# A table by node, put and fetched by indirect DMA, replaced by a join of two sorted lists

### Which function is being tuned?

```python
deg  = segment_sum(ones, src, num_segments=n)
dinv = where(deg > 0, 1.0 / sqrt(maximum(deg, 1.0)), 0.0)
coef = (dinv[src] * dinv[dst])[:, None]
out  = relu(segment_sum((node_states @ kernel)[dst] * coef, src, num_segments=n) + bias)
```

### Which lines change?

The table, its puts and its fetches go. `transform_sums0` now ends with a preparation: the key of each target, and a table in SBUF of the differences from row to row of keys and of degree and place. A class `Join` works in rounds of four tiles, 49 in all. In each, TensorE spreads the targets over the partitions, VectorE compares them with the first key of each partition (pick), TensorE multiplies the marks with the three parts of the table (393 columns), ScalarE copies the keys out of PSUM, and VectorE picks the equal key's value (choose). 24 rounds run in `weigh`, and 25 in `finish`, one for each group. After the rounds `finish` works out place and degree factor.

```diff
+    def begin_join(self):
+
+        self.join_tables = self.ctx.enter_context(ExitStack())
+
+        def sb(name, shape, dt=F32):
+            return self.join_tables.enter_context(self.nc.sbuf_tensor(name, shape, dt))
+
+        self.dst_key, self.row_key = sb("dst_key", [P, T]), sb("row_key", [P, 1])
+        self.tail_steps, self.line_key = sb("tail_steps", [P, 3, COLUMNS], BF16), sb("line_key", [TH, 2, 2, P], BF16)
+        self.rank, self.joined = sb("rank", [P, T]), sb("joined", [P, T])
...
-def put_nodes(m, pool, g, s_put):
-    for t in range(g * G, (g + 1) * G):
-        pool.indirect_dma_start(m.node_table, bass.IndirectOffsetOnAxis(ap=m.tail_idx[BY_SRC][:, t:t + 1], axis=0),
-                                m.node_src[:, t, :], None, bounds_check=N - 1, oob_is_err=False).then_inc(s_put, 16)
-def get_nodes(m, pool, s_got):
-    for t in range(T):
-        pool.indirect_dma_start(m.node_dst[:, t, :], None, m.node_table,
-                                bass.IndirectOffsetOnAxis(ap=m.dst_idx[BY_SRC][:, t:t + 1], axis=0)).then_inc(s_got, 16)
-    pool.wait_ge(s_got, 16 * T)
+class Join:
+    def __init__(self, nc, m, ctx, rounds, name, room=None):
+        def sb(nm, shape, dt=F32):
+            return ctx.enter_context(nc.sbuf_tensor(name + nm, shape, dt))
+        def psum(nm):
+            return ctx.enter_context(nc.psum_tensor(name + nm, [P, 512], F32))
...
+    def look_up(self, pe):
+        m, matmul = self.m, self.nc.tensor.matmul
+        def look(n):
+            pe.wait_ge(self.s_picks, n + 1)
+            for k in range(FOUND_TILES):
+                j = n * FOUND_TILES + k
+                if j >= 2:
+                    pe.wait_ge(self.s_found, j - 1)
+                for part in range(3):
+                    last = matmul(self.candidates[j % 2][:, 0:COLUMNS], self.picks[n % 2][:, k * P:(k + 1) * P], m.tail_steps[:, part, :],
+                                  start=part == 0, stop=part == 2)
+                last.then_inc(self.s_candidates, 1)
+        for n, r in enumerate(self.rounds):
+            if n >= 2:
+                pe.wait_ge(self.s_picks, n - 1)
+            for k in range(FOUND_TILES):
+                b, q = divmod(r * FOUND_TILES + k, TH)
+                row = m.ident_half[0:TH, q:q + 1].to_broadcast([TH, P])
+                for part in (0, 1):
+                    last = matmul(self.spread[n % 2][:, k * P:(k + 1) * P], row, m.line_key[:, part, b, :], start=part == 0, stop=part == 1)
+            last.then_inc(self.s_spread, 1)
+            if n >= 1:
+                look(n - 1)
+        look(len(self.rounds) - 1)
+    def keep(self, act, n):
+        if n not in range(len(self.rounds)):
+            return
+        if n >= 1:
+            act.wait_ge(self.s_rank, n)
+        for k in range(FOUND_TILES):
+            j = n * FOUND_TILES + k
+            act.wait_ge(self.s_candidates, j + 1)
+            if n >= 1:
+                act.wait_ge(self.s_found, j - FOUND_TILES + 1)
+            self.nc.scalar.activation(self.kept[:, k, :], self.candidates[j % 2][:, 0:1 + T], ACT.Copy).then_inc(self.s_kept, 1)
+        act.wait_ge(self.s_kept, (n + 1) * FOUND_TILES)
+        r = self.rounds[n]
+        self.nc.scalar.activation(self.m.rank[:, r * FOUND_TILES:(r + 1) * FOUND_TILES], self.kept[:, :, 0], ACT.Copy).then_inc(self.s_rank, 1)
+    def pick(self, dve, n):
+        if n < len(self.rounds):
+            dve.wait_ge(self.s_spread, n + 1)
+            self.nc.vector.tensor_scalar(self.picks[n % 2][:, :], self.spread[n % 2][:, :], self.m.row_key[:, 0:1], None,
+                                         ALU.is_ge).then_inc(self.s_picks, 1)
+    def choose(self, dve, n, k):
+        if n not in range(len(self.rounds)):
+            return
+        j = n * FOUND_TILES + k
+        t = self.rounds[n] * FOUND_TILES + k
+        dve.wait_ge(self.s_kept, j + 1)
+        if j >= 2:
+            dve.wait_ge(self.s_found, j - 1)
+        self.nc.vector.scalar_tensor_tensor(self.chosen[j % 2], self.kept[:, k, 1:1 + T], self.m.dst_key[:, t:t + 1],
+                                            self.candidates[j % 2][:, 1 + T:COLUMNS], ALU.is_equal, ALU.mult,
+                                            accum_out=self.m.joined[:, t:t + 1]).then_inc(self.s_found, 1)
+    def finish(self, eng):
+        eng.wait_ge(self.s_found, len(self.rounds) * FOUND_TILES)
+        eng.wait_ge(self.s_rank, len(self.rounds))
...
+            pe.wait_ge(s_uts, NG)
+            pe.wait_ge(s_key, 1)
+            for b in (0, 1):
+                last = nc.tensor.transpose(ut[1][0:TH, 512 + b * P:512 + (b + 1) * P], m.dst_key[:, b * TH:(b + 1) * TH], m.ident[:, :])
+            last.then_inc(s_lines, 1)
+            pe.wait_ge(s_planes, 1)
+            for n in range(3):
+                last = nc.tensor.matmul(ut[n // 2][:, n % 2 * 512:n % 2 * 512 + COLUMNS], between_rows[:, :], planes[:, n, :], start=True, stop=True)
+            last.then_inc(s_steps, 1)
...
+            prep = Steps(dve, s_prep)
+            prep.link(v.tensor_copy(key[:, :], m.dst_idx[BY_SRC][:, :]))
+            prep.link(v.tensor_scalar(flag[:, :], key[:, :], float(HALF), 2.0, ALU.is_ge, ALU.mult))
...
+            v.tensor_scalar(m.dst_key[:, :], key[:, :], float(KEY_SHIFT - CODE), None, ALU.add).then_inc(s_key, 1)
+            code, tail = m.code[BY_SRC][:, 1:T + 1], m.tail[BY_SRC][:, :, 0]
...
+            prep.inc(v.tensor_copy(m.row_key[:, 0:1], key[:, 0:1]))
+            dve.wait_ge(s_numbers, 2)
+            prep.inc(v.scalar_tensor_tensor(table[:, 1:1 + T], key[:, :], float(KEY_SHIFT), tail, ALU.add, ALU.mult))
+            prep.link(v.tensor_tensor(flag[:, :], numbers[:, :], tail, ALU.mult))
+            prep.link(v.scalar_tensor_tensor(table[:, 1 + T:COLUMNS], m.tail_degree[:, :], 256.0, flag[:, :], ALU.mult, ALU.add))
+            prep.link(v.tensor_copy(table_i[:, :], table[:, :]))
+            for n in range(3):
+                prep.inc(v.tensor_scalar(planes_i[:, n, :], table_i[:, :], 255 << 8 * n, None, ALU.bitwise_and))
+            prep.wait()
+            v.tensor_copy(planes[:, :, :], planes_i[:, :, :]).then_inc(s_planes, 1)
+            dve.wait_ge(s_lines, 1)
...
+            prep.inc(v.tensor_copy(m.line_key[:, 1, :, :], line_low[:, :, :]))
+            prep.inc(v.tensor_scalar(m.line_key[:, 0, :, :], line_high[:, :, :], float(-KEY_SHIFT), None, ALU.add))
+            dve.wait_ge(s_steps, 1)
+            for n in range(3):
+                prep.inc(v.tensor_copy(m.tail_steps[:, n, :], ut[n // 2][:, n % 2 * 512:n % 2 * 512 + COLUMNS]))
+            prep.wait()
...
                     gather(pool, hg[slot], m.h0_table, m.src_idx[o], g, s_hg[slot])
-                    put_nodes(m, pool, g, s_put)
             every_turn(body)
-            pool.wait_ge(s_put, 16 * T)
...
-    s_got = m.lasting_sem("nodes_got")
+    join = Join(nc, m, ctx, range(0, JOIN_FIRST), name + "join_", rooms[0:2])
...
-    @block.gpsimd
-    def _(pool):
-        get_nodes(m, pool, s_got)
...
+                join.pick(dve, g)
...
-                steps.link(v.tensor_tensor(out, row, s, ALU.mult))
+                steps.inc(v.tensor_tensor(out, row, s, ALU.mult))
                 for k in range(G):
+                    if k < FOUND_TILES:
+                        join.choose(dve, g - 1, k)
+                    steps.wait()
...
+        join.finish(dve)
...
+            join.keep(act, g - 1)
...
+        join.look_up(pe)
...
+        join = Join(nc, m, ctx, range(JOIN_FIRST, FOUND_ROUNDS), name + "join_")
...
+        @block.tensor
+        def _(pe):
+            join.look_up(pe)
+        @block.scalar
+        def _(act):
+            for n in range(len(join.rounds)):
+                join.keep(act, n)
+            act.wait_ge(s_degree, 1)
+            nc.scalar.activation(root[:, :], at_least[:, :], ACT.Sqrt).then_inc(s_root, 1)
...
+                    join.pick(dve, g)
+                    steps.inc(v.tensor_tensor(tmp[:, :, :], m.carry[:, :, :].to_broadcast([P, G, D]),
                                                m.first[o][:, group(i, slot), :].to_broadcast([P, G, D]), ALU.mult))
-                    steps.link(v.tensor_tensor(tmp[:, :, :], tmp[:, :, :], m.rows[:, group(i, slot), :], ALU.add))
+                    join.choose(dve, g - 1, 0)
+                    steps.wait()
+                    steps.inc(v.tensor_tensor(tmp[:, :, :], tmp[:, :, :], m.rows[:, group(i, slot), :], ALU.add))
+                    join.choose(dve, g - 1, 1)
+                    steps.wait()
                     if heads > 1:
                         split = tmp[:, :, :].rearrange("p g (h c) -> p (g h) c", c=width)
                         per_head = total[:, group(i, slot), :].rearrange("p g h -> p (g h)").unsqueeze(2).to_broadcast([P, G * heads, width])
                     else:
                         split, per_head = tmp[:, :, :], total[:, group(i, slot), :].to_broadcast([P, G, D])
```

(130 more changed lines are left out.)

19 lines of the change are left out of this document (9 added, 10 removed).

### Where does the old version spend its time?

The page is one execution under the profiler, slowest core; times in us unless marked ns, Lnnn a source line. Parts: engine busy times, 40 slices in busy tenths (PEclk is TensorE's granted clock), DMA queues, the critical chain, the costliest instruction groups (busy, mean ns, idle before and its releaser), DMA issues. The chain is left out here.

```text
span 3659.7 us, 31935 instructions
## 1 busy us (share of the span) xinstructions
PE 1467.6 (40%) x6906; PEld 1063.0 (29%) x6906; DVE 2478.9 (68%) x7109; ACT 1040.4 (28%) x1913; POOL 2571.6 (70%) x2382
## 2 busy tenths in 40 slices
PE   0154002666000045555500000029964767775763
PEld 0033002554000044554500000016642434443653
DVE  6677887553876767777688266637647999995542
ACT  0000333221000044444411000014425777774000
POOL 6672775777788777777577767767737777770676
PEclk9998556887555566666755555555556888887555
DMA  8392442111777532333166022224435454440232
GB/s 349 108 385 56 109 103 63 40 38 39 265 272 268 189 100 87 98 98 101 51 216 223 1 79 86 81 76 151 149 98 113 104 118 107 106 119 22 90 95 72
DMA packets 182687, 450.49 MB, mean 123 GB/s; under 512 B 54336, under 2 KB 84549, under 8 KB 182578
## 3 DMA queue, kind: packets, MB, share of 16 engines
q1 hardware_dynamic: 90568, 247.27, 19.8%
q0 software_dynamic: 75264, 124.63, 14.4%
q10 hardware_dynamic: 16746, 77.48, 5.4%
HBM read 221.05 MB, written 232.72 MB: 124 GB/s over the span
## 5 line engine op out<-in xcount | busy, mean ns | idle before, releaser
L794 POOL DMA_INDIRECT out_x<-f_row,tail_idx x392 | 416.6, 1063 | 244.7 <-issue 118.7
L786 POOL DMA_INDIRECT dense_xd<-in_x,dst_idx x196 | 264.8, 1351 | 76.6 <-issue 59.8
L794 POOL DMA_INDIRECT h_table<-t_d,tail_idx x196 | 226.0, 1153 | 92.0 <-issue 57.5
L1428 PE MATMUL at_turned<-ident,at_h 128*128 128x128 f32 x392 | 95.4, 419 | 465.1 <-ACT at_h L1394 412.7
L934 POOL DMA_INDIRECT node_dst<-node_table,dst_idx x196 | 213.2, 1088 | 94.6 <-issue 62.3
L927 POOL DMA_INDIRECT node_table<-node_src,tail_idx x196 | 233.9, 1193 | 59.7 <-issue 59.7
L2086 PE MATMUL kan_val<-kan_cube,w_kan 128*128 128x512 f32 (+1 forms) x672 | 274.7, 567 | 0.0
L786 POOL DMA_INDIRECT kan_ys<-out_x,src_idx x196 | 228.9, 1168 | 59.8 <-issue 59.1
L786 POOL DMA_INDIRECT l_got<-wide_rows,edge_no x196 | 185.1, 944 | 115.3 <-issue 59.1
L1897 POOL DMA_INDIRECT kan_hd<-d_rows,node_dst x196 | 222.2, 1134 | 60.0 <-issue 60.0
L786 POOL DMA_INDIRECT l_yd<-out_x,dst_idx x196 | 193.1, 985 | 69.3 <-issue 59.4
(11 more groups left out here) (384 smaller groups left out, 5531.6 us busy)
## 6 DMA issues: line engine op xcount, KB each, us to landing
bulk_rows<-in_x SPq DMA_DIRECT2D x55, 896.0 KB, 5.7
out_x<-bulk_rows ACTq DMA_DIRECT2D x55, 896.0 KB, 4.7
h_table<-more_zeros SPq DMA_DIRECT2D x36, 704.0 KB
h_table<-table_zeros SPq DMA_DIRECT2D x35, 704.0 KB
x_src<-l_got SPq DMA_DIRECT2D x28, 448.0 KB, 3.1
x_dst<-dense_xd ACTq DMA_DIRECT2D x28, 448.0 KB, 2.6
at_xs<-x_src SPq DMA_DIRECT2D x28, 448.0 KB, 3.8
at_xd<-x_dst SPq DMA_DIRECT2D x28, 448.0 KB
```

Source lines behind the costliest of these rows:

```text
L786: pool.indirect_dma_start(out[:, k, :], None, table, bass.IndirectOffsetOnAxis(ap=idx[:, t:t + 1], axis=0)).then_inc(sem, 16)
L794: pool.indirect_dma_start(table, bass.IndirectOffsetOnAxis(ap=idx[:, t:t + 1], axis=0), rows[:, k, :], None, bounds_check=N - 1, oob_is_er ...
L1428: ins = nc.tensor.transpose(turned_rows[:, k * D:(k + 1) * D], h[:, side * G + k, :], m.ident[:, :])
```

### How fast was the old version?

| What | us |
|---|---|
| Time, median of 3 | 3660.3 |
| Profiled execution, its own time | 3661.4 |
| Its span | 3659.7 |
| `attend`: first to last put of GpSimd | 1270.1 to 1800.2 |
| `softmax` with `weigh`: first to last fetch of GpSimd | 1833.4 to 2108.0 |
| VectorE's last instruction in `weigh`, its end | 2042.6 |
| VectorE's first instruction in `finish` | 2119.2 |
| `finish`, 2112 to 2410: GpSimd busy, VectorE busy | 222.7, 184.0 |
| Granted TensorE clock in `attend`, share of full | 0.66 |

### What happened to the run time?

The kernel now needs 2.3% less time.

The changed kernel takes 3577.93 us (median of four runs, 3575.59 to 3578.66) against 3661.75 us of the kernel before on the same chip (four runs). The ratio is 0.977, with a 95% interval of 0.9756 to 0.9783: about 84 us less. The profiled execution took 3577.5 us, with a span of 3575.8 us against 3659.7.

What follows compares the result with a forecast made beforehand. GpSimd was taken to bound attend, then VectorE or the ScalarE and TensorE loop, at 16.3 us a group. Terms of -81 (attend), -4 (weigh), +5 (finish) and +5 (preparation) gave -75: 3585 us, range 3540 to 3630.

Steps and rivals of the forecast that it cites:

- GpSimd sets the pace in the score phase: In attend, puts and gathers fill GpSimd for 539 of 543 us; without the puts it needs 246 us.
- VectorE's 15 us: In attend, one possible next pace: VectorE busy 383.6 us plus some 34 us of small gaps, 15 us a group.
- a loop of ScalarE and TensorE at about 17.2: In attend, the other possible pace: ScalarE and TensorE passing work back and forth, about 17.2 us at mean clock 0.66.
- the clock's gain: In attend, a busier TensorE may be granted more clock, taking the group from 17.2 to 16.3 us.
- The gap behind VectorE in the fetch phase: In weigh, little but GpSimd ran after VectorE ended, from 2042.6 to 2112 us: about 70 us.
- 24 rounds spend 73: In weigh, each join round costs VectorE 2.4 us plus 0.6 us of waiting; 24 rounds make some 73 us.
- the wait for ScalarE: In weigh's rounds, an estimated 0.6 us of waiting for TensorE and ScalarE between the second and fourth choice.
- the waits for bulk rows: In weigh, these waits are partly filled by the rounds, which puts the phase at -4 us.
- 5 us of friction: In finish, 2.4 us of join fit into about 3 us VectorE can spare each group, with some friction: +5 us.
- The preparation outlasts the last scatter by 5 us: After transform_sums0, some 35 short steps in a row end about 5 us after the last scatter: +5 us.
- the two small terms: The +5 us for the join in finish and the +5 us for the preparation after transform_sums0.
- The forecast way to be slower: Choices wait 5 us a round over 49 rounds while attend stays at 17.2: about 3800 us; chance of slower 0.07.

### Why was the prediction right, and where its terms were not?

The main cause of the measured 84 us is that 196 indirect puts left the GpSimd queue of the attention-score phase, where GpSimd had set the pace. With these puts alone left out the kernel took 3597.3 us against 3661.6, 64 of the 84 us. With 112 puts given back to the changed kernel, 27 groups of the phase took 455.9 us against 453.4 in the execution traced, so in that phase it was mainly the length of the queue that had cost; that kernel took 3588.6 us in the median, and where the other executions lost the rest of these 11 us is not known. The rest came mostly from the 196 indirect fetches in the next phase: left out without any join they were worth 74 us (3587.6 us), and the join gave 61 us of it back on VectorE.

Point by point:

- *GpSimd sets the pace in the score phase, and the puts are more than half of its queue.* Right. A group of seven tiles went from 19.28 to 16.79 us, and GpSimd now waits 185.9 us for ScalarE.
- *The next limit is VectorE's 15 us or a loop of ScalarE and TensorE at about 17.2, say 16.3; so 81 us are saved.* The limit was named rightly, the size was not. The loop holds the phase at 16.79 us: ScalarE never waits for VectorE there. The phase saved 65.7 us. The step that failed is the size of the clock's gain, 0.9 us a group, in the hope that a busier TensorE is granted more; it was 0.5 us. The granted mean went from 0.67 (1300 to 1780 us) to 0.70 only (1300 to 1720 us). The gain came in the last matmuls of a group, the key and value products, for which ScalarE waited 2.5 us in place of 3.0; the second of a group's two sets of transposes and the query products, both links of the loop, still run at 0.50. With 31 transposes a group that nobody reads added to keep TensorE busy, the mean clock was 0.93, a group took 15.31 us, and the kernel 3533.5 us. So the clock kept back about 1.5 us a group, and beyond that VectorE would have held.
- *The gap behind VectorE in the fetch phase is about 70 us, and 24 rounds spend 73; so -4 us.* Right in its mechanism, with both sizes off. The gap was 77.3 us (the phase took 209.1 us without fetches, 286.4 with them). The rounds cost 60.9 us, 2.5 each in place of 3.0: the wait for ScalarE was 1.0 us a round and not 0.6, but the waits for bulk rows (8.1 us) filled up, and the next step starts 0.35 us after a choice, not 0.41. The result is -16.4 us.
- *The join adds 5 us of friction where the rows are completed and scattered.* It added nothing (-0.3 us). VectorE had waited 76.4 us for scatters there, and now waits 47.9.
- *The preparation outlasts the last scatter by 5 us.* It outlasts it by 0.3 us. The next phase starts 11.35 to 11.36 us after the start of the last scatter in the five traced kernels that have the preparation, and 11.05 to 11.07 us after it in the three that have not. That the phase took 3.6 us less is no effect of the change: it ended at 916.1 to 919.3 us in the three kernels without the preparation, and at 915.8 to 919.3 in the five with it.

So the total, forecast at -75 and measured at -84 us, was met in part by luck: an error of 15 us in the score phase was made up by 12 us in the fetch phase and 14 us in the two small terms, of which the 3.6 us of the preparation's phase lie within the spread between runs. The forecast way to be slower, 5 us of waiting in each round, did not occur.

One thing was believed and fell: that any cut in a link of the loop shortens the phase. ScalarE's copy of the value rows made 0.65 us shorter gained nothing (3580.9 us): the key products ran at a granted 0.85 in place of 0.96, and the wait for them took back 0.45 us. A larger cut, ScalarE's normalised rows made 1.3 us a group shorter, brought 0.6 us (3557.6 us). That the loop holds the phase is shown by the waits and by the run with TensorE kept busy. Why the clock moves as it does is not shown by these runs.

The Trainium skill, page "TensorE: Matmul & The Clock Gate", section "HAM oscillation — how this bites in real kernels", describes bursts of matmuls with waits between them, where each burst starts at the slow clock again. The changed kernel's trace agrees: in the two groups read (1495.8 to 1529.2 us) the clock stands at 0.50 at the start of the burst and reaches 0.96 only in its last part. The remedies of this page of the Trainium skill are a restructured loop or a larger matrix, which no run here tried; added work that nobody reads did it here, by 44 us.

### What carries over to other kernels?

When a queue that sets the pace is emptied, price the phase by the next closed loop: find the two engines that wait only for each other and add up their links, at the clock that the rows show for each link and not at a mean. A gap behind an engine can pay for new work, but measure the gap with the work gone, as the trace with it shows only its end. If a short TensorE burst is a link of the loop, its clock is a term of its own, and both more work in the waits and less work elsewhere can move it.

### What did the runs show of the hardware?

- Added work made TensorE's useful work faster: 31 transposes a group in its waits took 14 query matmul records from 3.54 to 1.89 us, the second transposes from 1.73 to 0.97 us, and the kernel from 3577.9 to 3533.5 us.
- The granted clock stayed at 1.00 for most of the 3.9 us that TensorE sat idle behind the key products (1512.0 to 1515.9 us), and was down to 0.50 at 1515.5 us, before the next burst began: the fast clock was spent on a wait.
- ScalarE's instruction on 128x16 elements still took 2.13 us for seven against 2.79 for 128x128: most of it does not depend on the width.
